# Another order of calls in a delta-rule layer's software pipeline, and a second semaphore for its block copies

### What is the reference?

```python
xn = _layernorm(x)                                    # x: (4, 512, 256)
mixed = _silu(conv4(xn @ W_qkv))                      # causal, 4 taps
q, k, v = split(mixed)                                # 16 q/k heads, 32 v heads, 128 wide
z = xn @ W_z;  beta = sigmoid(xn @ W_b)
g = -exp(A_log) * softplus(xn @ W_a + dt_bias)
q = _l2norm(q) * DK ** (-0.5);  k = _l2norm(k)
def step(S, xs):                                      # scanned over the 512 tokens
    S = S * exp(gt)
    kS = einsum('bhk,bhkv->bhv', kt, S)
    S = S + bt * kt (vt - kS)
    o = einsum('bhk,bhkv->bhv', qt, S)
s = (o * rsqrt(mean(o * o) + 1e-6) * norm_w * _silu(z)) @ W_out
return x + s * _silu(_L0_ffn_ref(xn))
```

### Which lines change?

All engines but SyncE get another order of the same calls within a step; SyncE issues the same six block copies in another order and counts the last two with a semaphore of their own. `halves_w` then waits for four copies, and `solve(0)` for the other two. No instruction that computes is added or removed.

```diff
@@ -559,8 +559,8 @@
         GT_BANK, OUT_BANK, Z_BANK = (0, 2), (3, 1), (5, 3)
 
 
-        rows_in, cols_in, win_in, wz_in, wout_in, norm_in, diag_in, full_in = (
-            sem(s) for s in ("rows_in", "cols_in", "win_in", "wz_in", "wout_in", "norm_in", "diag_in", "full_in"))
+        rows_in, cols_in, win_in, wz_in, wout_in, norm_in, diag_in, half_in, inv_in = (
+            sem(s) for s in ("rows_in", "cols_in", "win_in", "wz_in", "wout_in", "norm_in", "diag_in", "half_in", "inv_in"))
 
 
         init, pool_passed = sem("init"), sem("pool_passed")
@@ -610,7 +610,8 @@
             sp.dma_start(cols[0][:, :], prep[:, 0:1, :]).then_inc(cols_in, 16)
             sp.dma_start(sums_row[:, :, :, :].rearrange("p k u t -> p k (u t)"),
                          g_rows[:, 0:U * C].unsqueeze(0).to_broadcast([P, 2, U * C])).then_inc(rows_in, 16)
-            sp.sem_inc(full_in, BASE)
+            sp.sem_inc(half_in, BASE)
+            sp.sem_inc(inv_in, BASE)
             for i in range(NK):
                 for b in range(BATCH):
                     p = b % 2
@@ -651,9 +652,11 @@
 
                     after(xqT_done, n(XT) + XT)
                     for rows in BLOCKS[:2]:
-                        sp.dma_start(invT[rows, :, rows], xqT[rows, :, :]).then_inc(full_in, 16)
-                    for rows in BLOCKS:
-                        sp.dma_start(inv[p][rows, :, rows], xq[rows, :, :]).then_inc(full_in, 16)
+                        sp.dma_start(invT[rows, :, rows], xqT[rows, :, :]).then_inc(half_in, 16)
+                    for rows in BLOCKS[2:]:
+                        sp.dma_start(inv[p][rows, :, rows], xq[rows, :, :]).then_inc(half_in, 16)
+                    for rows in BLOCKS[:2]:
+                        sp.dma_start(inv[p][rows, :, rows], xq[rows, :, :]).then_inc(inv_in, 16)
 
             for k, (used, count) in enumerate(((ksq_done, 1), (qsq_done, 1), (v_ps, 2), (decay_done, 2))):
                 sp.wait_ge(used, (STEPS + (used is decay_done)) * count + BASE)
@@ -687,6 +690,7 @@
                         pe.wait_ge(r_done, n(6) + 2 * c)
                     else:
                         pe.wait_ge(x64_done, n(1) + 1)
+                        pe.wait_ge(inv_in, n(32))
                         pe.wait_ge(upd_done, n(4))
                         pe.wait_ge(st_done, n(5))
                     for g in range(REP):
@@ -766,7 +770,7 @@
             def halves_w(n):
 
                 pe.wait_ge(x32_done, n(3) + 1)
-                pe.wait_ge(full_in, n(96))
+                pe.wait_ge(half_in, n(64))
                 pe.wait_ge(z_done, n(2))
                 for u in range(U):
                     last = nc.tensor.matmul(ps[HALF_BANK][H:P, u * H:(u + 1) * H], bmat[0:H, u, H:P], invT[0:H, u, :],
@@ -869,8 +873,8 @@
 
                     project(1)
                     join_w(n)
+                    join_x(n)
                     project(0)
-                    join_x(n)
                     by_token(1)
                     halves_w(n)
                     project(2)
@@ -886,6 +890,7 @@
                     read_state(1)
                     by_token(0)
                     solve(1)
+                    by_token(2)
                     k_products(0)
                     attend(1)
                     pe.wait_ge(wz_in, (i + (1 if b == 0 else 2)) * 16)
@@ -893,16 +898,16 @@
                     project_z(tb, 0)
                     read_state(2)
                     project_z(tb, 1)
+                    solve(2)
                     spread_rows()
-                    solve(2)
                     pe.wait_ge(ksq_done, n(1) + 1)
                     pe.wait_ge(kw_done, n(2) + 2)
                     project_out(n, 0, loads)
                     project_out(n, 1, loads)
                     pe.wait_ge(qsq_done, n(1) + 1)
                     project_out(n, 2, loads)
+                    project_out(n, 3, loads)
                     attend(2)
-                    by_token(2)
                     merge_w(0)
                     read_state(3)
                     merge_x(0)
@@ -910,11 +915,10 @@
                     pe.wait_ge(acc_done, n(2) + 1)
                     project_z(tb, 2)
                     attend(3)
-                    project_out(n, 3, loads)
+                    by_token(3)
                     merge_w(1)
                     project_z(tb, 3)
                     merge_x(1)
-                    by_token(3)
             n = counts(NK, 0)
             read_state, solve, attend = scan_parts(1, n)
             join_w(n)
@@ -1096,38 +1100,38 @@
 
                     first_tap(1)
                     take_join(n)
+                    silu(1)
                     first_tap(0)
-                    silu(1)
-                    if b == 2:
-                        act.wait_ge(out_ps, n(2))
-                        scale_out_weights(i + 2)
                     squares_by_token(1)
                     take_halves(n)
                     silu(0)
                     first_tap(2)
+                    if b == 2:
+                        act.wait_ge(out_ps, n(2))
+                        scale_out_weights(i + 2)
                     take_updates(0)
+                    first_tap(3)
                     take_transposes(n, 0)
-                    first_tap(3)
                     take_transposes(n, 1)
+                    silu(2)
                     take_state_part(1)
                     take_updates(1)
-                    silu(2)
                     exp_decay((b + 1) % BATCH, n(4) + 8, n(2) + 2, 0)
+                    squares_by_token(0)
+                    exp_decay((b + 1) % BATCH, n(4) + 8, n(2) + 2, 1)
                     take_state_part(2)
-                    squares_by_token(0)
                     squares(0)
                     take_updates(2)
-                    exp_decay((b + 1) % BATCH, n(4) + 8, n(2) + 2, 1)
                     silu(3)
+                    take_v(0)
                     take_merge(0)
                     squares(1)
                     take_state_part(3)
                     take_updates(3)
                     squares(2)
-                    gate_z(n, 0)
                     squares(3)
                     take_merge(1)
-                    take_v(0)
+                    gate_z(n, 0)
                     gate_z(n, 1)
                     take_v(1)
             n = counts(NK, 0)
@@ -1340,9 +1344,9 @@
                     gating(n, 0)
                     taps(1)
                     join(n, r)
+                    gating(n, 1)
                     taps(0)
                     k_beta()
-                    gating(n, 1)
                     halves(n, r)
                     taps(2)
                     b_of_head(0)
@@ -1354,17 +1358,17 @@
                     new_state(1)
                     output(1)
                     compact()
+                    decayed_k(0)
                     residual(2)
-                    decayed_k(0)
                     decayed_k(1)
                     substitute()
                     new_state(2)
                     output(2)
+                    scores_of_head(0)
+                    residual(3)
                     add_out(n, (b - 2) % BATCH, 0)
-                    residual(3)
+                    scores_of_head(1)
                     merge(0)
-                    scores_of_head(0)
-                    scores_of_head(1)
                     output(3)
                     add_out(n, (b - 2) % BATCH, 1)
                     merge(1)
@@ -1509,12 +1513,12 @@
                     decays_by_beta(1)
                     log_decays((b + 1) % BATCH, i * (16 * BATCH) + 16 * (b + 2), n(2) + 2, n(4) + 4)
                     blocks8()
+                    mask_level(0)
                     rows8()
-                    mask_level(0)
+                    mask_level(1)
+                    k_norms()
+                    output_norms(n, 1 - p)
                     q_norms()
-                    k_norms()
-                    mask_level(1)
-                    output_norms(n, 1 - p)
             n = counts(NK, 0)
             output_norms(n, 1)
 
```

### What did one profiled run look like?

One profiled execution on the slowest core, in us unless ns is written; L12 is line 12 of the kernel. 1 busy time (PEld: TensorE's weight loads), 2 busy tenths in 40 slices (PEclk: granted clock), 3 DMA queues, 4 the chain that ended last, 5 costly groups with the idle time before them and its releaser, 6 DMA issues.

```text
span 3060.6 us, 88021 instructions
## 1 busy us (share of the span) xinstructions
PE 2701.9 (88%) x34330; PEld 1974.6 (65%) x34330; DVE 2185.7 (71%) x4880; ACT 1632.1 (53%) x5068; POOL 1093.0 (36%) x1391
## 2 busy tenths in 40 slices
PE   3399997999999999999999999999999999999995
PEld 2155555667667766666666666676667667776664
DVE  3223324778887888888888888888888888888883
ACT  2111111666665666666666666666666666666662
POOL 0221012334444444444434444444444444444430
PEclk9799997999999999999999999999999999999997
DMA  1521121111111111111111111111111111111111
GB/s 40 154 59 39 20 58 46 42 47 44 38 46 37 47 45 47 45 45 46 46 46 46 46 46 46 46 46 46 46 46 46 46 46 46 46 46 46 46 46 58
DMA packets 225646, 146.87 MB, mean 48 GB/s; under 512 B 187456, under 2 KB 195936, under 8 KB 225120
## 3 DMA queue, kind: packets, MB, share of 16 engines
q1 hardware_dynamic: 219104, 123.58, 14.1%
q0 software_dynamic: 6144, 17.83, 2.6%
HBM read 115.81 MB, written 2.70 MB: 39 GB/s over the span
## 4 chain that ended last, share of the span: by engine, by line
PE 63%; issue 12%; POOL 4%; DVE 3%; ACT 1%; POOLq 0%; DVEq 0%; ACTq 0%
PE rps L807 13%; PE rps L732 7%; PE rps L740 6%; PE rps L694 4%; PE rps L824 3%; PE rps L711 3%; PE rps L679 3%; PE rps L837 3%; PE rps L863 3%; PE rps L854 3%; PE rps L704 3%; PE rps L682 2%; PE rps L772 2%; PE rps L781 2%; PE rps L723 2%
## 5 line engine op out<-in xcount | busy, mean ns | idle before, releaser
L1260 DVE SCALAR_TENSOR_TENSOR conv<-rps,w_in,conv 128x509 f32<-128x509 f32 (+2 forms) x768 | 571.4, 744 | 91.2 <-ACT conv L1048 73.1
L807 PE MATMUL rps<-xnT,w_in 128*128 128x512 f32 x1024 | 534.3, 647 | 13.5 <-DVE cols L1242 13.5
L1459 POOL TENSOR_TENSOR decay_b<-decay,beta_k 128x512 f32<-128x512 f32 x128 | 133.4, 1063 | 587.9 <-DVE beta_k L1276 587.9
L1204 DVE SCALAR_TENSOR_TENSOR gated<-o,o_r,z 128x128 f32<-128x128 f32 x528 | 339.9, 704 | 2.9 <-POOL o_r L1416 2.1
L962 ACT ACTIVATE upd<-rps 128x256 f32<-128x256 f32 x260 | 100.9, 388 | 381.4 <-PE rps L694 381.4
L1048 ACT ACTIVATE conv<-rps,w_in 128x512 f32<-128x512 f32 x256 | 175.9, 687 | 238.0 <-PE rps L807 235.3
L807 PEld LDWEIGHTS rps<-xnT,w_in 128*128 128x128 f32 x1024 | 184.7, 201 | 155.8 <-issue 134.6
L740 PE MATMUL rps<-w_z,xnT 128*128 128x256 f32 x1040 | 279.2, 391 | 1.0 <-ACT z L997 0.7
L732 PE MATMUL rps<-w_outn,gatedT 128*128 128x256 f32 x1056 | 252.8, 383 | 1.0 <-ACT gatedT L991 0.7
L441 DVE TENSOR_TENSOR silu_g<-fps_u,silu_g 128x512 f32<-128x512 f32 x68 | 47.0, 691 | 277.5 <-PE fps_u L460 128.3
L732 PEld LDWEIGHTS rps<-w_outn,gatedT 128*128 128x128 f32 x1056 | 192.4, 192 | 22.8 <-ACT gatedT L991 1.1
(11 more groups left out here) (216 smaller groups left out, 6389.4 us busy)
## 6 DMA issues: line engine op xcount, KB each, us to landing
sums_row<-g_rows SPq DMA_DIRECT2D x65, 1024.0 KB, 5.1
scale<-comb_rows POOLq DMA_DIRECT2D x40, 256.0 KB, 5.6
w_in<-in_w_in SPq DMA_DIRECT2D x17, 520.0 KB, 3.4
bq<-bmat SPq DMA_DIRECT2D x256, 32.0 KB, 2.0
inv<-xq SPq DMA_DIRECT2D x256, 32.0 KB, 1.9
w_z<-in_w_z SPq DMA_DIRECT2D x17, 256.0 KB, 2.6
w_out<-in_w_out SPq DMA_DIRECT2D x17, 256.0 KB, 5.2
invT<-xqT SPq DMA_DIRECT2D x128, 32.0 KB, 1.9
```

Of the source, the lines that this page charges most:

```text
L807: last = nc.tensor.matmul(ps[PROJ_BANK[j]][:, :], w_in[:, m * 4 * P + j * P:m * 4 * P + (j + 1) * P], xnT[:, m, b * T:(b + 1) * T], start= ...
L1204: nc.vector.scalar_tensor_tensor(gated[:, c, part], o[:, c, part], o_r[:, u:u + 1], z[:, c, part], ALU.mult, ALU.mult).then_inc(gated_done, 1)
L1260: nc.vector.scalar_tensor_tensor(conv[:, j, shift:T], ps[PROJ_BANK[j]][:, 0:T - shift], w_in[:, k:k + 1], conv[:, j, shift:T], ALU.mult, A ...
L1459: nc.gpsimd.tensor_tensor(decay_b[:, us, :], decay[:, us, :], beta_k2[:, us].unsqueeze(2).to_broadcast([P, NC_, C]), ALU.mult).then_inc(db ...
```

### How fast was the old version?

| | before |
|---|---|
| time, median of 3 | 3058.06 us (3046.1 to 3063.58) |
| profiled execution, time | 3062.27 us |
| profiled execution, span | 3060.6 us |
| TensorE (PE) busy | 2701.9 us, 88% |
| VectorE (DVE) busy | 2185.7 us, 71% |
| ScalarE (ACT) busy | 1632.1 us, 53% |
| GpSimd (POOL) busy | 1093.0 us, 36% |
| granted TensorE clock, mean | 0.966 |

### What was predicted before the run?

The prediction took TensorE to set the pace of the 64 steps. From 3058 us it took 118 (gap before solve) and 8 (copies), added 8 (join_x) and 5 (small waits): 2945 us, range 2905 to 3000.

### Faster or slower?

The edit saved 6.2% of the run time.

The kernel after takes 2866.36 us (median of 4, 2861.95 to 2873.82) against 3059.86 us for the kernel before in the same runs (median of 4): ratio 0.938, 95% interval 0.9349 to 0.9411, so 193 us faster. The profiled execution has a span of 2865.6 us, 195.0 less than before.

The account below looks back on a forecast made before the run.

Parts of the forecast that it names:

- Why the group was slow: Second gating group on VectorE: overlap with GpSimd's decays-by-beta product makes it 4.26 us; beside an idle GpSimd about 1.1.
- The gap before solve(0): TensorE's wait for VectorE before each step's first solve: 118 of 120.8 us over the run should go.
- only idle times were summed: Whole-kernel sum: changes in TensorE's waits, -118, -8, +8 and +5 us, applied to 3058 us, giving 2945 us.
- The wait for the copies: 64-level merge, line 772: fewer copies to wait for gives back perhaps 8 of 10.9 us.
- The new wait in join_x: join_x directly after join_w: TensorE waits some 0.5 us per step, mostly moved from silu(1)'s 43.6 us; 8 us charged.
- Small waits: ScalarE and VectorE: the new order of merges and copies may add small waits, charged 5 us.

### Why was the prediction right in direction and too small?

**The main cause.** The kernel is faster because VectorE's second gating group no longer runs at the same time as GpSimd's two-input instructions: its four products take 1.12 us and not 4.26, and TensorE's gap of 120.8 us before the first solve of each step falls to 1.0. Moving that one call ahead of taps(0) and k_beta in the kernel before gave 2899.5 of 3054.8 us, ratio 0.951; the whole change gives 0.938; and with that one call put back the changed kernel is as slow as before (0.9993, 0.997 to 1.0015).

**Why the group was slow: right, and shown.** The prediction took the overlap with GpSimd for the cause of 4.26 against 1.09 us. With all calls in their old places and GpSimd alone made to wait until the group was done, the group took 1.14 us and the kernel 2902 us (0.9516). The Trainium skill ("SBUF — State Buffer", section "Who interferes with whom") says that a VectorE instruction with two SBUF inputs contends with a GpSimd instruction that reads SBUF, and (section "SBUF: two separate sides") that whoever starts first has the shared pair of ports for its whole instruction. The trace agrees with it: of the four products of the kernel before, the first three (1539.46 to about 1543.5) end within about 0.15 us behind the ends of three GpSimd instructions, at about 1540.4, 1541.4 and 1543.3, and the fourth, which begins once the third of these has ended, takes 0.34 us. Rows of that step (start, duration):

```profile
1539.46 1.05 DVE L1204 SCALAR_TENSOR_TENSOR gated<-o,o_r,z 128x128 f32<-128x128 f32 x1
1540.33 1.09 POOL L1459 TENSOR_TENSOR decay_b<-decay,beta_k 128x512 f32<-128x512 f32 x1
1541.38 1.94 POOL L1424 TENSOR_TENSOR log_d<-sums_row,cols 128x1024 f32<-128x1024 f32 x1
```

The taps, which read one operand from PSUM, take 2.30 us beside GpSimd and 2.30 without.

**The gap before solve(0): right.** The prediction counted 118 of 120.8 us as saved; 1.0 us of the gap is left in the kernel after.

**The step that failed: only idle times were summed.** The prediction subtracted the gap from the span and left every matmul at its duration, so it ended at 2945 us, with a lower bound of 2905. TensorE's busy time, which the sum left unchanged without a reason, fell too, by 65.3 us with the same 34330 instructions; that is most of the 79 us by which the sum was too high. In the kernel before, some of the gaps were followed by some microseconds at a granted clock of 0.50, in which project(3) took 3.08 us and not 1.88. The runs tie this to the gap: with four useless matmuls put into it and VectorE as late as ever, the kernel's own matmuls took 38.0 us less and the whole kernel 24 us less (0.9926, 0.9898 to 0.9954) though about 109 us of work was added. The Trainium skill ("TensorE: Matmul & The Clock Gate", section "HAM oscillation — how this bites in real kernels") describes a matmul kernel whose clock falls back to the lower level at the wait in every pass of its loop; the trace agrees in part: 16 of the 60 gaps before the solve were followed by a dip (a stretch at the lower clock), and mean clocks over 100 us were 0.93 to 0.98 before against 1.00 after. Eight more dips stood behind the wait of TensorE for ScalarE's silu(1), 0.67 us a step. With the group of gating moved alone the 16 are gone and 11 stand behind silu(1); with only that group put back, in the kernel after, 25 stand behind the gap and none behind a wait for silu(1), which that kernel does not have; the whole change leaves none. So both parts of the change were needed for an undisturbed clock. How much of the 65 us is the clock can be estimated: TensorE worked for 136.4 us at a granted clock of 0.50 in the kernel before and for 34.6 us in the kernel after, and since a projection matmul takes up to 1.22 us there and 0.59 otherwise, about half of each is lost, 68 and 17 us. That makes 51 us. The other 14 us arose at the full clock; in part they are the solve's own matmuls, whose records cover 45.7 us behind the gap and 39.6 us without it, and the rest was not followed up.

**The wait for the copies: the size was right for the kernel before, but not what the second semaphore is worth.** The prediction gave 8 us back for fewer copies in the 64-level merge; that wait fell from 17.1 to 6.5 us. Yet with the semaphore and the copies' order alone undone in the changed kernel, the time is 2903 us and the wait 41.1 us. The new order brings TensorE to the merge sooner, since nothing waits for silu(1) any more, and without the second semaphore the time won there (43.6 us) is largely lost again to the copies. So the other moves and the semaphore part are worth about 35 us together: gating and the moves without the semaphore give 0.951, no better than gating alone, and all of it 0.938. The second semaphore on the old order was not tried; there the wait that it could shorten is 16.0 us with gating moved.

**The new wait in join_x: right in kind, the net on the other side.** It is 35.6 us, about the 0.5 us a step foreseen, against 43.6 us no longer spent on silu(1); the prediction had charged 8 us for the exchange. Small waits were charged 5 us; the merges' (L867) grew by 9.5 us and that for GpSimd's rows, 8.6 us, went.

In figures of the profiled executions: 120 us for the gap, 65 for the shorter busy time (an estimated 51 of them the clock) and about 10 for the other waits make the 195 us.

### What carries over to other kernels?

When the same VectorE instruction has two durations in one kernel, look at what GpSimd runs beside it: here a move of four instructions was worth 5%, and so was one wait on GpSimd. A recurring idle gap of TensorE can cost more than its length, since matmuls behind it may run at the lower clock; look at the granted clock behind the gap before summing idle times. A wait that is short now can become the next bound once an earlier one is gone, so its worth is not read from its present length.

### What was not expected of the hardware?

Gaps of 2.0 to 2.5 us, once a step of about 38 us, were enough for stretches at 1.2 GHz in a kernel that keeps TensorE about 91% busy there, and so were waits of 0.67 us with or without another short wait right behind; without both the loop ran at a granted clock of 1.00. And the overlap slowed almost only one side: GpSimd's product took 1063 ns on average beside gating and 1040 without, where a product of gating took 704 ns on average (both groups together) and 342.
